# Two graph layers on one core: hop chunks, k and messages loaded through the queue of ScalarE

### What does this kernel compute?

```python
def gated(x, adj):                       # first layer, N = 8192, D = 128
    messages = x @ W_msg + b_msg
    q, k = messages @ W_q, messages @ W_k
    probs = sigmoid(q @ k.T / sqrt(128) + gate_bias)
    aggregated = (probs * adj * adj) @ messages
    updated = relu(concatenate([x, aggregated], axis=1) @ W_upd + b_upd)
    return layernorm(updated) * gamma + beta

def hop(x, adj):                         # second layer
    a = adj + eye
    d = rsqrt(a.sum(-1))
    return relu((a * d[:, None] * d[None, :]) @ x @ W + b)

x = layernorm(x + gated(x, adj))
x = layernorm(x + hop(x, adj))
```

### Which lines change?

Hop chunks are issued by ScalarE behind its `high` of the chunk's last tile, save the first two of every range and, in the tail, the odd ones, which SyncE keeps. ScalarE also issues the columns of k and of the messages, at other points of the step than SyncE did. Gate chunks, q, y, x, residuals and stores stay with SyncE. What is computed and what is transferred stays as it was.

```diff
--- before.py
+++ after.py
@@ -325,20 +325,6 @@
                     sp.dma_start(q_dram[:, 0, col_at(c)], p_qhi.bitcast(F32)).then_inc(q_kept, DMA)
                     sp.dma_start(q_dram[:, 1, col_at(c)], p_qlo.bitcast(F32)).then_inc(q_kept, DMA)
 
-            def load_stationary(j):
-                c = (j // NC + j) % NC
-                before = j // 2 - NC // 2
-                if before == 0:
-                    sp.wait_ge(k_kept[j % 2], DMA * NC // 2)
-                    sp.wait_ge(m_kept[j % 2], DMA * NC // 2)
-                if j == NC:
-                    sp.wait_ge(k_kept[1], DMA * NC // 2)
-                    sp.wait_ge(m_kept[1], DMA * NC // 2)
-                sp.wait_ge(logits_done, 2 * V * (j - 1))
-                sp.dma_start(k_sb[j % 2][:, :, :].bitcast(F32), k_dram[:, :, col_at(c)]).then_inc(k_in[j % 2], DMA)
-                sp.wait_ge(agg_done, 2 * V * (j - 1))
-                sp.dma_start(m_sb[j % 2][:, :], m_dram[c]).then_inc(m_in[j % 2], DMA)
-
             def load_q(rg, h):
                 sp.wait_ge(q_kept, DMA * 2 * (NC - 1))
                 sp.wait_ge(logits_done, rg * RANGE - (0 if h else V))
@@ -409,7 +395,7 @@
                 rg, at = divmod(step, RANGE)
                 for t in plan.tiles_of[step]:
                     if t.v == V - 1 and t.chunk + 2 < len(plan.chunks[t.hop_only]):
-                        if not t.hop_only or plan.chunk_range[t.chunk + 2] == plan.chunk_range[t.chunk]:
+                        if not t.hop_only or (step >= plan.tail and t.chunk % 2):
                             sp.wait_ge(turned, t.n + 1)
                             load_chunk(sp, t.hop_only, t.chunk + 2)
                 if step == 1:
@@ -418,8 +404,6 @@
                     keep_chunk(c)
                     if c + 1 < NC:
                         load_x(c + 1)
-                if step < GATES and step % (2 * V) == V + 1 and NC <= step // (2 * V) + 1 < NC * NC:
-                    load_stationary(step // (2 * V) + 1)
                 if step < GATES and at == RANGE - 1 and rg < NC - 1:
                     load_q(rg + 1, 0)
                 if step < GATES and at == 2 and rg > 0:
@@ -531,6 +515,30 @@
 
         @block.scalar
         def _(act):
+            def column_of(j):
+                if j == NC:
+                    for p in range(2):
+                        act.wait_ge(k_kept[p], DMA * NC // 2)
+                        act.wait_ge(m_kept[p], DMA * NC // 2)
+                return (j // NC + j) % NC
+
+            def load_k(j):
+                c = column_of(j)
+                act.wait_ge(logits_done, 2 * V * (j - 1))
+                act.dma_start(k_sb[j % 2][:, :, :].bitcast(F32), k_dram[:, :, col_at(c)]).then_inc(k_in[j % 2], DMA)
+
+            def load_m(j):
+                c = column_of(j)
+                act.wait_ge(agg_done, 2 * V * (j - 1))
+                act.dma_start(m_sb[j % 2][:, :], m_dram[c]).then_inc(m_in[j % 2], DMA)
+
+            def next_chunk(t, step):
+                n = t.chunk + 2
+                if t.hop_only and t.v == V - 1 and n < len(plan.chunks[1]):
+                    if plan.chunk_range[n] == plan.chunk_range[t.chunk] and not (step >= plan.tail and t.chunk % 2):
+                        act.wait_ge(turned, t.n + 1)
+                        load_chunk(act, True, n)
+
             def m_columns(c):
                 act.wait_ge(mt_ps, c + 1)
                 act.wait_ge(k_ps, c)
@@ -650,12 +658,17 @@
             for step in range(STEPS):
                 if step < GATES:
                     sigmoid(step)
+                if (step + 1) % (2 * V) == 0 and NC <= (j := (step + 1) // (2 * V) + 1) < NC * NC:
+                    load_k(j)
                 if step + 1 < GATES:
                     square(step + 1)
+                if step % (2 * V) == 1 and NC <= (j := step // (2 * V) + 1) < NC * NC:
+                    load_m(j)
                 if step + 1 < STEPS:
                     for t in plan.hops_of[step + 1]:
                         if t.split >= 0:
                             high(t)
+                        next_chunk(t, step + 1)
                 if (c := at_pro("mt_rd", step)) is not None:
                     m_columns(c)
                 if (c := at_pro("qhi", step)) is not None:
```

### What did one profiled run look like?

How to read it: one execution, slowest core, us unless ns; L and a number is a source line. 1 busy time by engine, 2 the same in 40 slices (tenths; PEclk the granted TensorE clock), 3 DMA queues, 4 the chain that set the end, 5 groups by cost and what they waited for, 6 DMA issues and landing times.

```text
span 3057.3 us, 25976 instructions
## 1 busy us (share of the span) xinstructions
PE 2624.5 (86%) x8326; PEld 1582.3 (52%) x8326; DVE 1728.4 (57%) x1929; ACT 1515.2 (50%) x1729; POOL 1992.3 (65%) x1321
## 2 busy tenths in 40 slices
PE   7999889969996999789995999969999699995644
PEld 4555445536553556345653666536665356553333
DVE  5676567547654655465554666535665455654443
ACT  4565646545555455644554544545545444442223
POOL 4676757748774777657774777748776577763432
PEclk9999889979998999889997999989999899997877
DMA  9999789889978997799788998889988879889664
GB/s 232 230 258 245 158 199 229 199 175 215 201 179 177 228 204 179 163 211 222 159 196 184 204 216 184 189 186 195 213 193 200 174 166 213 186 168 197 135 140 96
DMA packets 494685, 588.27 MB, mean 192 GB/s; under 512 B 18387, under 2 KB 453334, under 8 KB 494550
## 3 DMA queue, kind: packets, MB, share of 16 engines
q1 hardware_dynamic: 494550, 586.62, 87.5%
HBM read 548.54 MB, written 38.01 MB: 192 GB/s over the span
## 4 chain that ended last, share of the span: by engine, by line
PE 57%; DMA 15%; SPq 8%; issue 7%; ACT 6%; DVE 5%; POOL 3%; DVEq 0%; POOLq 0%; ACTq 0%
PE acc L748 20%; PE lg L733 16%; PE hop_ps L773 10%; PE hop_ps L780 8%; DMA nat_h<-in_adj 7%; SPq L266 6%; DMA nat_g<-in_adj 5%; DVE adjT L881 3%; DMA nat_h<-in_x 2%; DVE sq L888 1%; ACT lg L560 1%; ACT nat_h L588 1%; DMA k_sb<-k_split 1%; POOL degp L475 1%; ACT sq L556 1%
## 5 line engine op out<-in xcount | busy, mean ns | idle before, releaser
L748 PE MATMUL acc<-sq,m_sb 128*128 128x512 f32 x2048 | 1008.6, 616 | 190.3 <-DVE sq L888 190.1
L481 POOL TENSOR_TENSOR adj_lo<-adjT,adj_hi 128x1024 fp32r<-128x1024 f32 x256 | 609.4, 2382 | 691.9 <-ACT adj_hi L567 691.6
L733 PE MATMUL lg<-q_sb,k_sb 128*128 128x512 f32 x3072 | 1022.1, 469 | 20.0 <-DMA k_sb<-k_split 11.8
L888 DVE TENSOR_TENSOR sq<-lg,sq 128x1024 f32<-128x1024 f32 x512 | 621.3, 1213 | 691.8 <-ACT lg L560 691.5
L560 ACT ACTIVATE lg<-lg,gb_col 128x1024 f32<-128x1024 f32 x512 | 555.9, 1086 | 911.7 <-PE lg L733 910.1
L881 DVE STREAM_TRANSPOSE adjT<-nat_g 128x1024 f32<-128x1024 f32 x512 | 623.5, 1225 | 353.9 <-DMA nat_g<-in_adj 218.0
L733 PEld LDWEIGHTS lg<-q_sb,k_sb 128*128 128x128 f32 x3072 | 595.0, 194 | 372.4 <-issue 243.2
L475 POOL TENSOR_TENSOR degp<-degp,adjT 128x512 f32<-128x512 f32 x496 | 635.7, 1282 | 76.7 <-DVE adjT L881 39.6
L748 PEld LDWEIGHTS acc<-sq,m_sb 128*128 128x128 f32 x2048 | 393.0, 196 | 541.8 <-issue 352.8
L477 POOL TENSOR_TENSOR degp<-degp,adjT 128x512 f32<-128x512 f32 x496 | 634.8, 1280 | 38.9
L556 ACT ACTIVATE sq<-adjT 128x1024 f32<-128x1024 f32 x512 | 537.8, 1050 | 64.3 <-DVE adjT L881 64.3
(11 more groups left out here) (95 smaller groups left out, 678.2 us busy)
## 6 DMA issues: line engine op xcount, KB each, us to landing
nat_g<-in_adj SPq DMA_DIRECT2D x512, 512.0 KB, 11.2
nat_h<-in_adj SPq DMA_DIRECT2D x288, 512.0 KB, 10.3
k_sb<-k_split SPq DMA_DIRECT2D x56, 1024.0 KB, 13.9
m_sb<-messages SPq DMA_DIRECT2D x56, 512.0 KB, 13.4
y_s<-y_split SPq DMA_DIRECT2D x21, 512.0 KB, 12.3
k_split<-k_sb SPq DMA_DIRECT2D x8, 1024.0 KB, 4.5
q_split<-nat_h SPq DMA_DIRECT2D x14, 512.0 KB, 7.0
q_sb<-q_split SPq DMA_DIRECT2D x14, 512.0 KB, 11.2
```

Of the source, the lines that this page charges most:

```text
L481: nc.gpsimd.tensor_tensor(adj_lo[t.split % SPLIT][:, :], adjT[t.n % RING][:, :], adj_hi[t.split % SPLIT][:, :].bitcast(F32), ALU.subtract) ...
L733: last = nc.tensor.matmul(lg[g % 2][:, bank(slot)], k_sb[j % 2][:, kp, tile_at(2 * t.v + slot)], q_sb[:, qp, bank(h)], start=(kp == 0 and ...
L748: last = nc.tensor.matmul(acc[:, bank(h)], m_sb[j % 2][:, tile_at(2 * t.v + slot)], sq[g % SQR][:, bank(slot)], start=(at in (0, V) and sl ...
L888: nc.vector.tensor_tensor(sq[g % SQR][:, :], lg[g % 2][:, :], sq[g % SQR][:, :], ALU.mult).then_inc(gated, 1)
```

### How long did it take before?

| | before |
|---|---|
| median of 3 (lowest, highest) | 3061.27 us (3057.59, 3070.24) |
| the profiled execution's own time | 3059.4 us |
| its span | 3057.3 us |
| busy PE / DVE / ACT / POOL | 2624.5 / 1728.4 / 1515.2 / 1992.3 us |
| share of the time of 16 DMA engines in packets | 87.5% |
| moved | 588.27 MB, mean 192 GB/s |
| mean granted TensorE clock | 0.931 of full speed |

### What happened to the run time?

The edit hardly moved the run time (+0.44%).

| | before | after |
|---|---|---|
| median of 20 | 3059.95 us | 3072.42 us |
| lowest to highest | 3051.57 to 3070.24 us | 3064.5 to 3084.11 us |
| ratio, 95% interval | | 1.0044 (1.003 to 1.0057) |
| the profiled execution's span | 3057.3 us | 3081.2 us |

The two profiled executions lie 24 us apart, the medians 12.5 us.

A forecast was written before the change was run, and what follows sets the result against it. The prediction took SyncE's in-order issuing to hold back hop chunks in the closing stretch and k in the gate stretches. It summed 3061 - 45 - 15 + 20 = 3021 us and predicted 3020 us, range 2975 to 3062.

The forecast's parts named there:

- k and messages early: Gate stretches: loading k early removes most of logits' 11.8 us wait and about as much before weight loads; 15 us less.
- The tail: Closing stretch: with even chunks on ScalarE, the 34.9 us period nears 27 us over about six periods; 45 us less.
- ScalarE held up by issuing: Before the closing stretch: some 36 chunk issues at about 2.06 us, plus k and messages, delay sigmoids; 20 us more.
- the way to slower that I had named as the strongest: Stretches with TensorE fully busy: 36 ScalarE issues at 3 us hold up sigmoids, near 3085 us; slower had chance 0.11.

### Why was the prediction wrong?

I forecast 3020 us and 0.75 for faster; the kernel became 12.5 us slower. The main cause: 7 of the 56 pairs of loads of k and messages, 1.5 MB each time, now travel ahead of the gate chunks for which VectorE waits after a column's normalisation. The stretch from the store of the normalised column to the turning of the second of these chunks grew from 47.2 to 52.3 us in the seventh range and from 326.5 to 364.3 us over the seven ranges that have it. With only these seven pairs of loads given back to SyncE, behind those chunks as before, the kernel took 3032.5 us in place of 3072.4. With them on ScalarE's queue still, but issued behind those chunks, it took 3043.9, and the seven stretches 324.3.

**k and messages early, put at 15 us less: right in what it removes, wrong in sign.** The idle time before the logits' matmuls fell from 20.0 to 2.4 us. (The 14.3 us for which the weight loads waited for k are the same three waits as the 11.8 us of the matmuls and don't add to them.) But the term counted who had waited for k and not who would wait behind it. Moved alone, k and messages made the kernel 34 us slower (3092.6 against 3058.4 us). This is the step that failed. The row for it could be read ahead of time: on the page before, VectorE waited 218.0 us for gate chunks, against 11.8 us of the logits for k. And the DMA engines were busy all through the stretch (share 1.09 before, 1.08 after), so there was no gap for a load brought forward: the gate chunk issued right behind k was turned 17.8 us after the store in place of 13.3.

A load's place in SyncE's order was also its priority. The Trainium skill says, in "DMA: Bandwidth & Descriptors", section "Queues, rings and completion order", that each DMA engine goes round-robin between the queues that have work. By that rule a load on an otherwise empty second queue doesn't stand behind the first queue's backlog, and gets ahead. The trace agrees: after the change the messages, issued on ScalarE's queue 4 us behind the first hop load of the seventh range's stretch, land at 2044.8 us, 9.1 us later. SyncE's eight hop loads of that stretch take 13.8 to 16.0 us each, so even the first of them lands at 2045.4 us or later: the messages overtake those issued ahead of them. Over all loads of k the median from issue to landing is 13.9 us on SyncE's queue and 9.4 us on ScalarE's. k itself had no backlog to overtake in that stretch: it is issued 0.35 us ahead of the gate chunk, on engines that stood idle (share 0.00 in the 5 us before). That a second queue isn't needed for the loss is shown by the kernel before with the same loads issued earlier on its one queue: 3083.4 against 3058.4 us.

**The tail, put at 45 us less: right in mechanism, three times too large.** With only the even chunks of the tail on ScalarE the kernel was 14.6 us faster. Two things were missing. First, a column takes 29.8 us, not the 27 I estimated (34.9 before), and five periods got shorter, not six: the last five, from residual load to residual load, took 176.7 us before and 152.9 us after, 23.8 us less. I took the residual's wait off the even chunk but left too little for the store, which still holds the odd one. The chain of waits after the change shows what stands between an odd chunk's landing and the issue of the next one (start us, us, what):

```profile
2936.03 12.03 DMA nat_h<-in_adj
...
2953.46 3.57 PE lg L835 x16
...
2957.32 1.91 ACT nat_g L632 x7
...
2962.30 0.33 SPq L378
...
2966.19 11.81 DMA nat_h<-in_adj
```

From the landing at 2948.06 us the matmuls of the output, their scaling and the normalisation pass before the store, and only then the next odd chunk goes out. Second, the tail's start got slower, by 10.8 us up to those five periods. Most of it is there at the first wait: ScalarE issues the first chunk 3.7 us behind the last gate tile, where SyncE had issued it 2.1 us ahead of it, and the chunk takes 14.6 us from issue to turning in place of 12.7. VectorE's first wait there was 2.87 us before and is 10.56 us now:

```profile
2706.79 1.25 DVE L881 STREAM_TRANSPOSE adjT<-nat_h 128x1024 f32<-128x1024 f32 x1 [2.87 <-DMA nat_h<-in_adj]
```

```profile
2737.02 1.94 ACTq L266 DMA_DIRECT2D nat_h<-in_adj  x4
2741.06 50.60 SPq L266 DMA_DIRECT2D nat_h<-in_adj  x12
...
2751.59 1.25 DVE L894 STREAM_TRANSPOSE adjT<-nat_h 128x1024 f32<-128x1024 f32 x1 [10.56 <-DMA nat_h<-in_adj]
```

From the last gate tile on, the traces give 23.8 - 10.8 = 13 us gained in all.

**ScalarE held up by issuing, put at 20 us more: it exists, and what it costs alone no run separates.** With only the hop chunks on ScalarE its sigmoids stood behind issues for 37.2 us in 10 places, and that kernel took 3025.6 us, 33 us less than before. So the way to slower that I had named as the strongest, ScalarE blocked by hop chunks, isn't what happened. Its time of 3085 us doesn't come out of its own figures either: 36 chunks at 3 us are 108 us, and in place of the 20 us they give 3109.

**Not in the sum at all: hop chunks ahead of the tail.** Of the 33 us that hop chunks on ScalarE bring, about 15 are the tail's (6 to 21 by the interval). The rest came ahead of it, 18.8 us by the traces. Over the whole kernel VectorE's waits for hop chunks fell from 190.7 to 158.3 us, those for gate chunks from 218.0 to 198.2 us. Why the waits ahead of the tail got shorter wasn't tested.

The sum by what was measured: 3060 us, 33 less for the hop chunks, and 47 more for k and messages on top of them (3072.4 - 3025.6), 40 of those in the seven stretches. What is not settled is how the loss in these stretches divides between being ahead, starting earlier and the sharing of the rate by two queues. With one queue and k started 7.3 us later it was 23 us, with two it is 38.

### What carries over to other kernels?

Before a load is moved to a queue of its own, look at what it stood behind and whether the DMA engines are busy there: where they are, an early load that nobody needs yet is paid for by the one that is awaited. Move the loads whose consumer is at the point of waiting, and leave those with slack behind it. For a loop whose loads are serialised by waits of other transfers in the same queue, count the whole path from landing to the next issue that stays, not only the wait that goes.

### What did the runs show of the hardware?

- How long an issue holds its engine depends on what is under way. In the kernel before, SyncE's issue of 512 KB took 0.43 us at the shortest right behind the store of x1, with the DMA engines idle until then, and up to 4.74 us within the second gate chunk. Four such issues took ScalarE 1.94 us at the tail's start and 5.65 us at 2937.75 us, beside SyncE's loads.
- The rate follows what is loaded. In the stretch of the seventh range, 5-us windows that hold only loads of the adjacency show 210 to 212 GB/s before. Windows in which k, messages or y pass show 254 to 343 GB/s, at a share no higher (1.05 to 1.09 against 1.12 and 1.13). With k and messages brought forward on one queue it was 313 and 263 GB/s where they pass. So the 239 GB/s of the stretch after the change, against 228 before, need not come from the second queue: k and messages are in the second figure.
- TensorE's granted clock in this stretch was 0.83 before and 0.77 after, with 27.69 us of matmuls in 47 us and 29.94 us in 53 us. Before the change the 5-us windows show 1.00, the level of 2.4 GHz, from 2007 to 2032 us, and 0.50, the level of 1.2 GHz, from 2037 to 2052 us; from 2032 to 2047 us TensorE ran no matmul. What the lower clock costs beyond the wait wasn't tested.
- The median landing time of a load is no measure of its use: k's fell from 13.9 to 9.4 us, and moving k and messages alone made the kernel 34 us slower.
